# Result rows stored by sixteen indirect DMAs from GpSimd in place of eight plain stores from SyncE

### Which function is being tuned?

```
x = x + attention(layernorm(x))            # x: 8 x 256 x 128, one head of width 128
h = layernorm(x)
logits = h @ gate_w.T                      # 8 experts
sel, rw = argmax(logits), sigmoid(max(logits))
for e in range(8):
    xs = h * (rw * (sel == e))
    out += (xs @ w_up[e].T) * silu(xs @ w_gate[e].T) @ w_down[e].T
return x + out
```

### What does the change do?

GpSimd fills a table of row numbers, `out_row` (row `p` of tile `t` is `128*t + p`), and stores each tile of 128 tokens with an indirect DMA that scatters its 128 rows by that table. GpSimd's loop is unrolled, so that stores of earlier batches stand between its steps; the stores of batches 3 to 7 stand behind all of its arithmetic. SyncE keeps its loads and the wait for the end. The bytes stored and their places are the same.

```diff
-            with sp.Fori(0, BATCHES - 1) as h:
-                sp.wait_ge(y_done, h + 1)
-                sp.dma_start(batch_tiles(out_dram, h), batch_tiles(y_all, h)).then_inc(out_stored, 16)
-            sp.wait_ge(y_done, BATCHES - 1 + BT)
-            sp.dma_start(batch_tiles(out_dram, LAST), batch_tiles(y_all, LAST)).then_inc(out_stored, 16)
-            sp.wait_ge(out_stored, 16 * BATCHES)
+            sp.wait_ge(out_stored, 16 * TILES)
...
+            def store(h):
+
+                for t in range(BT):
+                    pool.wait_ge(y_done, h + 1 if h < LAST else LAST + 1 + t)
+                    nc.gpsimd.indirect_dma_start(
+                        out=out.rearrange("b s d -> (b s) d"),
+                        out_offset=bass.IndirectOffsetOnAxis(ap=out_row[:, h * BT + t:h * BT + t + 1], axis=0),
+                        in_=y_all[:, h * BT + t, :], in_offset=None,
+                        bounds_check=BATCHES * SEQ - 1, oob_is_err=False).then_inc(out_stored, 16)
...
+            nc.gpsimd.iota(out_row[:, :], pattern=[[P, TILES]], base=0, channel_multiplier=1
+                           ).then_inc(out_row_set, 1)
...
+            pool.wait_ge(out_row_set, 1)
...
-            with pool.Fori(0, PAIRS) as pair:
-                for p in range(2):
-                    add_bias(pair * 2 + (LOOPED + p))
-                    inverse_std2(pair * 2 + (LOOPED + p - 1), 1 - p)
-                    normalise2(pair * 2 + (LOOPED + p - 1), 1 - p)
+            for i in range(LOOPED, BATCHES):
+                add_bias(i)
+                inverse_std2(i - 1, 1 - i % 2)
+                normalise2(i - 1, 1 - i % 2)
+                if i > LOOPED:
+                    store(i - LOOPED - 1)
             inverse_std2(BATCHES - 1, 1)
             normalise2(BATCHES - 1, 1)
+            for h in range(BATCHES - LOOPED - 1, BATCHES):
+                store(h)
```

More of the change, by code:

```diff
@@ L83, in layer_kernel @@
         scratch = sb("scratch", [1, 1])
+        out_row = sb("out_row", [P, TILES], mybir.dt.int32)
         eps = sb("eps", [P, TILES])
@@ L148, in layer_kernel @@
             sem("attn_in"), sem("bo_in"), sem("gate_up_in"), sem("down_in"), sem("router_in"))
-        out_stored = sem("out_stored")
+        out_stored, out_row_set = sem("out_stored"), sem("out_row_set")
         filled, wide_set = sem("filled"), sem("wide_set")
@@ L184, in layer_kernel @@
         x_dram = x.rearrange("b (h p) d -> p (b h) d", p=P)
-        out_dram = out.rearrange("b (h p) d -> p (b h) d", p=P)
         def batch_tiles(buffer, b):
```

### Where does the old version spend its time?

One profiled execution on the slowest core, in us unless ns is written; L12 is line 12 of the kernel. 1 busy time (PEld: TensorE's weight loads), 2 busy tenths in 40 slices (PEclk: granted clock), 3 DMA queues, 4 the chain that ended last, 5 costly groups with the idle time before them and its releaser, 6 DMA issues.

```text
span 105.3 us, 2133 instructions
## 1 busy us (share of the span) xinstructions
PE 95.5 (91%) x658; PEld 81.9 (78%) x658; DVE 71.7 (68%) x294; ACT 53.1 (50%) x159; POOL 31.4 (30%) x58
## 2 busy tenths in 40 slices
PE   4958997399799999999999999999998998998990
PEld 4947876377679698969896989799886986987890
DVE  2087959969865876587658765875568859639651
ACT  0414584546765683568356835784355254352210
POOL 2066399561639002800180019000700700000000
PEclk9997699999999999999999999999999999999998
DMA  3995000000000000100010001000200001010003
GB/s 29 294 338 138 0 0 3 0 6 0 0 0 0 3 0 6 50 0 3 0 50 0 0 0 50 0 0 0 56 0 0 0 16 37 0 50 6 0 0 100
DMA packets 5226, 3.25 MB, mean 31 GB/s; under 512 B 353, under 2 KB 4962, under 8 KB 5218
## 3 DMA queue, kind: packets, MB, share of 16 engines
q1 hardware_dynamic: 4784, 2.36, 8.0%
q10 hardware_dynamic: 434, 0.79, 3.0%
HBM read 2.10 MB, written 1.05 MB: 30 GB/s over the span
## 4 chain that ended last, share of the span: by engine, by line
PE 69%; DVE 7%; ACT 3%; issue 1%
PE down_bank L856 11%; PE gate_up_even L847 5%; PE attn_bank L807 3%; PE turn_bank L768 3%; PE gate_up_odd L847 3%; PE score_bank L790 3%; PE gate_up_even L848 3%; PE gate_up_even L849 3%; PE gate_up_even L845 3%; PE probs_bank L783 2%; PE gate_up_odd L848 2%; PE gate_up_odd L849 2%; PE probs_bank L799 2%; PE score_bank L847 2%; PE query_bank L777 2%; PE probs_bank L847 2%
## 5 line engine op out<-in xcount | busy, mean ns | idle before, releaser
L856 PE MATMUL down_bank<-down_w,hid_t 128*128 128x128 f32 x112 | 16.9, 276 | 0.0
L856 PEld LDWEIGHTS down_bank<-down_w,hid_t 128*128 128x128 f32 x112 | 14.6, 191 | 0.2
L231 POOL TENSOR_TENSOR var<-mv,eps 128x2 f32<-128x2 f32 x8 | 1.6, 196 | 43.4 <-DVE mv L550 43.4
L593 DVE TENSOR_TENSOR xs_lo<-turn_bank,xs_hi 128x256 fp32r<-128x256 f32 x8 | 3.4, 425 | 9.2 <-ACT xs_hi L383 9.2
L389 ACT ACTIVATE tanh_g<-gate_up_even 128x256 f32<-128x256 f32 x12 | 4.6, 385 | 8.3 <-PE gate_up_even L849 8.3
L600 DVE SCALAR_TENSOR_TENSOR silu<-tanh_g,gate_up_even 128x256 f32<-128x256 f32 x12 | 5.0, 417 | 5.2 <-ACT tanh_g L389 5.0
L847 PE MATMUL gate_up_even<-xs_hi,gate_up_lo 128*128 128x256 f32 x24 | 8.0, 333 | 0.0
L372 ACT ACTIVATE xs<-xm,route_w 128x128 f32<-128x128 f32 x16 | 5.5, 394 | 2.8 <-DVE route_w L589 2.8
L848 PE MATMUL gate_up_even<-xs_lo,gate_up_hi 128*128 128x256 f32 x24 | 6.7, 280 | 0.0
L849 PE MATMUL gate_up_even<-xs_hi,gate_up_hi 128*128 128x256 f32 x24 | 6.7, 280 | 0.0
L486 DVE BATCH_NORM_STATS2 stats<-x_all 128x6 f32<-128x128 f32 x16 | 3.4, 276 | 4.5 <-DMA x_all<-in_x 4.5
(11 more groups left out here) (208 smaller groups left out, 286.6 us busy)
## 6 DMA issues: line engine op xcount, KB each, us to landing
out_x<-y_all SPq DMA_DIRECT2D x8, 128.0 KB, 1.8
x_all<-in_x SPq DMA_DIRECT2D x1, 768.0 KB, 8.1
gate_up<-in_gate_up_t ACTq DMA_DIRECT2D x1, 512.0 KB, 6.9
attn_sb<-in_attn_w ACTq DMA_DIRECT2D x1, 257.5 KB, 3.7
x_all<-in_x SPq DMA_DIRECT2D x1, 256.0 KB, 4.5
down_w<-in_down_t SPq DMA_DIRECT2D x1, 256.0 KB, 8.2
bo_row<-in_bo ACTq DMA_DIRECT2D x1, 0.5 KB
router_w<-in_router_t ACTq DMA_DIRECT2D x1, 4.0 KB, 6.8
```

The lines of the kernel that those rows point to most:

```text
L856: last = nc.tensor.matmul(target[:, cols(t)], hid_t[:, p, c, cols(t)], down_w[:, c, :], start=(c == 0), stop=(c == CHUNKS - 1))
```

### How fast was the old version?

| | |
|---|---|
| time, median of 3 | 108.06 us (107.01 to 108.09) |
| profiled execution, its own time | 107.08 us |
| its span in the trace | 105.3 us |
| TensorE matmul, busy | 95.5 us (91%) |
| VectorE, busy | 71.7 us (68%) |
| ScalarE, busy | 53.1 us (50%) |
| GpSimd, busy | 31.4 us (30%) |
| stores, issue to landing | 1.8 us, 8 of 128 KB |

### What was expected?

The tail was taken to bound the end: four GpSimd calls from 101.67 us, 4.4 us, end at 106.07; landing at 107.5, span end near 107.9, 2.6 us later; added to 108.06, 110.7 us, range 108.6 to 113.0.

### Did it help?

The kernel now needs 4.5% more time.

The kernel with the change takes 112.61 us (median, 111.48 to 113.12), against 108.0 us for the kernel before in the same rounds: a ratio of 1.0447, with a 95% interval of 1.0387 to 1.0507. The profiled execution took 111.6 us with a span of 109.8 us, against 107.08 us and 105.3 us before. The times of a kernel fall into two groups some 1.2 us apart (before: 106.66 to 107.01 us and 107.94 to 108.4 us), so that a median of few runs can jump, and the ratio with its interval says more. A batch's sum is here VectorE's addition that writes its result to `y_all`; batches count from 0.

The account below looks back on a forecast made before the run.

Parts of the forecast that it names:

- The price of a call: GpSimd's four tail calls for batches 6 and 7: 1.1 us each, so 4.4 us, ending at 106.07 us.
- The start of the first call: In the tail on GpSimd: the four calls follow one another from 101.67 us, when batch 6 is summed.
- Landing and the end: After the last call: landing 1.4 us later as for a plain store, at 107.5; span ends near 107.9 us.
- The steady part at no cost: Before the tail, GpSimd's calls should cost nothing: it rests 7.67 us before a batch's next statistics.
- The way to the other side: At the tail, a GpSimd call costs at most SyncE's 0.40 us; time stays about 108.1 us; within 1%: 0.13.

### Why was the prediction right in its range, and where steps missed?

The main cause is the one forecast: at the end, four indirect DMAs for the last two batches (6 and 7, counted from 0) must be made one after another by GpSimd, where SyncE had needed one short issue of 0.40 us after the last sum. A batch's sum is VectorE's addition that writes its result. From the end of batch 6's sum to the end of the span it was 3.63 us before and 7.81 us with the change, which is 4.18 us of a loss of 4.5 us in the span. With the stores of batches 6 and 7 put back on SyncE alone, and twelve indirect calls left in place, it was 3.59 us and the time 107.57 us against 107.97 (ratio 1.0032, 0.9971 to 1.0093). With only those two batches on GpSimd it was 7.67 us and the time 110.97 us.

- **The price of a call** was estimated at 1.1 us, as the middle between a plain issue (0.40 us) and a store's time to landing (1.8 us). A call is busy for 0.97 us, and 0.30 us of issue follow before the next one, so that the starts stand 1.27 us apart. Four calls took 4.80 us from the start of the first to the end of the last, where 4.4 us were forecast. That the two are so near is luck: neither bound is a part of such a call, and a plain call of GpSimd took 0.55 us.
- **The start of the first call** was put right at the end of batch 6's sum. It came 0.80 us later, most of it issue time in GpSimd's queue. This term was left out of the sum, and is its largest miss. With plain DMAs from GpSimd it was 0.29 us.
- **Landing and the end** were taken over from the plain store, 1.86 us from the end of the issue to the end of the span. They took 2.21 us. With four or two indirect calls at the end alone it was 1.7 to 1.8 us, with plain calls by GpSimd throughout 2.2 us; what sets this half microsecond stayed open.
- **The steady part at no cost** did not hold. The forecast looked at whether GpSimd had time, 7.67 us of rest before a batch's next statistics, and it had. But in two turns the second store's call and GpSimd's addition of the bias, which that store pushes back, come to lie beside short instructions of VectorE. In one of these turns an instruction of 0.22 us lasted 0.64 us, until 0.12 us after the call, and the next, of 0.16 us, lasted 0.77 us, until the addition was done. The stretch from the first batch's sum to batch 6's sum grew by 0.31 us, all of it in these two turns. Without indirect stores in the steady part it was as before (59.29 us against 59.33), and with plain stores by GpSimd in the same places it was 59.29 us too. The Trainium skill, in "SBUF — State Buffer", section "SBUF: two separate sides", gives a rule for this: VectorE and GpSimd share one pair of ports, which an instruction that needs it holds for its whole length while the other waits. The trace agrees for the addition, with an end 0.03 us after that of GpSimd's instruction. That these waits are the cause of the growth, and how it divides between the calls and the addition, was read from the trace and not tried by itself.
- **The sum** of the misses is 0.40 + 0.80 + 0.35 + 0.32 = 1.87 us: from a forecast end of the span at 107.93 us to the measured 109.8. The time of 112.61 us lies inside the forecast range of 108.6 to 113.0, but 1.9 us above its likeliest case of 110.7 and 0.4 us under the range's end, for the two terms not counted (the lead of the first call, the steady part) and the two taken too small (the calls, the landing and the end).
- **The way to the other side**, a call as cheap as SyncE's, did not come about. With plain DMAs from GpSimd in the same places a call took 0.55 us without a gap, and the time was 108.96 us; so about three quarters of the loss, 3.14 of 4.18 us, is due to the indirect form. It is not the number of rows: with 64 rows in place of 128 a call still took 0.90 us. Nor is it the number of stores: sixteen plain stores from SyncE took 107.77 us against 108.26.

### What carries over to other kernels?

An engine with much idle time in the mean can still be the wrong place for the last stores: count the calls that must follow one another behind the last results, and price each by the distance between starts (1.27 us here), with the lead ahead of the first (0.80 us), not by its busy time alone. An indirect DMA that only writes consecutive rows pays that price for nothing, and halving its rows took off 0.07 us; if GpSimd must scatter, let it scatter the early tiles and leave the last ones to a plain queue, which here brought the time back to that of before (ratio 1.0032, 0.9971 to 1.0093). And when work moves into GpSimd's idle time, look at what it pushes back, and beside which instructions of VectorE both then land.

### What did the runs show of the hardware that was not expected?

- An indirect call's price is almost fixed: 0.97 us for 128 rows of 512 bytes, 0.90 us for 64, which is 1.1 ns a row (0.07 us / 64). The first one of a kernel with 128 rows took 1.20 to 1.21 us, and three right behind GpSimd's arithmetic 1.06 us.
- An indirect call, too, held up VectorE: twice an instruction of 0.17 or 0.22 us lasted 0.73 or 0.64 us and ended 0.14 or 0.12 us after the call. With half the rows, one of 0.22 us lasted 1.35 us, through the rest of the call and the whole addition behind it.
- The transfers themselves became no slower. The page's queues, after, then before (packets, MB, share of 16 engines):

```profile
q1 hardware_dynamic: 2608, 1.31, 4.4%
q0 software_dynamic: 512, 1.05, 2.8%
```

```profile
q1 hardware_dynamic: 4784, 2.36, 8.0%
```

The result's 1.05 MB went out in 512 packets from GpSimd's queue, where it had been 2176 packets of SyncE's (4784 - 2608), and it took a smaller share of the DMA engines, 2.8% against some 3.6% (8.0 - 4.4, if the loads took the same in both). So the loss at the end lies in the calls and in the waits around them, not in the data's own movement.
